# Grouped attention: row maxima one pair ahead, the shift as a fourth score product, the exponential straight from PSUM, two heads on two row halves

**Profiler page.** The page is one execution under the profiler, slowest core; times in us unless marked ns, Lnnn a source line. Parts: engine busy times, 40 slices in busy tenths (PEclk is TensorE's granted clock), DMA queues, the critical chain, the costliest instruction groups (busy, mean ns, idle before and its releaser), DMA issues. The chain is left out here.

```text
span 5285.1 us, 83408 instructions
## 1 busy us (share of the span) xinstructions
PE 4743.3 (90%) x29848; PEld 3522.9 (67%) x29848; DVE 3856.2 (73%) x5212; ACT 3187.4 (60%) x4815; POOL 2611.7 (49%) x1723
## 2 busy tenths in 40 slices
PE   6999999999977899699999969775999999999987
PEld 5777777777756677456666659554777777777766
DVE  5898898889874333567776646335988899898874
ACT  5777777777752445356665620234777777777762
POOL 3777777777751322111111142002777777777761
PEclk9999999999988999799999979997999999999998
DMA  1000000000000000222222200111000000000000
GB/s 53 7 1 7 7 1 7 7 7 1 1 17 16 12 0 0 50 40 44 44 49 41 30 34 0 66 44 37 2 6 7 7 1 7 7 7 1 1 4 29
DMA packets 34995, 92.96 MB, mean 18 GB/s; under 512 B 12896, under 2 KB 22368, under 8 KB 33504
## 3 DMA queue, kind: packets, MB, share of 16 engines
q1 hardware_dynamic: 34656, 88.47, 7.5%
HBM read 55.80 MB, written 2.10 MB: 11 GB/s over the span
## 5 line engine op out<-in xcount | busy, mean ns | idle before, releaser
L736 POOL TENSOR_TENSOR L_attn_sums<-L_attn_sums,L_attn_probs 128x1024 f32<-128x1024 f32 x512 | 1226.5, 2396 | 93.1 <-POOL L_attn_sums L736 70.0
L1010 ACT ACTIVATE L_attn_probs<-L_attn_ps_s,L_attn_bias_now 128x512 f32<-128x512 f32 x1664 | 1103.7, 688 | 122.0 <-PE L_attn_ps_s L773 101.6
L914 DVE TENSOR_TENSOR L_attn_ps_x<-L_attn_probs,L_attn_ps_x 128x512 f32<-128x512 f32 x1408 | 979.0, 695 | 156.5 <-ACT L_attn_probs L1010 112.5
L926 DVE TENSOR_TENSOR L_attn_probs<-L_attn_probs,L_attn_ps_x 128x3072 f32<-128x3072 f32 (+2 forms) x384 | 933.6, 2459 | 86.0 <-PE L_attn_ps_x L822 86.0
L1016 ACT ACTIVATE L_attn_probs<-L_attn_probs 128x3072 f32<-128x3072 f32 (+2 forms) x384 | 775.2, 2052 | 141.5 <-DVE L_attn_probs L926 138.3
L809 PE MATMUL L_attn_ps_u<-L_attn_probs,L_attn_v_sb 128*64 128x256 f32 (+1 forms) x6656 | 776.3, 384 | 0.0
L771 PE MATMUL L_attn_ps_s<-L_attn_g_hi,L_attn_ctx_hi 128*128 128x512 f32 x1664 | 712.7, 428 | 43.8 <-ACT L_attn_probs L1010 40.6
L1536 ACT ACTIVATE L_cross_probsT<-L_cross_ps_st 128x512 f32<-128x512 f32 (+1 forms) x832 | 491.9, 597 | 339.2 <-PE L_cross_ps_st L1280 321.1
L773 PE MATMUL L_attn_ps_s<-L_attn_g_hi,L_attn_ctx_lo 128*128 128x512 f32 x1664 | 665.6, 400 | 0.0
L772 PE MATMUL L_attn_ps_s<-L_attn_g_lo,L_attn_ctx_hi 128*128 128x512 f32 x1664 | 665.0, 400 | 0.0
L1418 DVE TENSOR_REDUCE L_cross_part<-L_cross_ps_s 128x1 f32<-128x804 f32 x512 | 497.3, 992 | 212.5 <-PE L_cross_ps_s L1267 210.0
(11 more groups left out here) (285 smaller groups left out, 9000.5 us busy)
## 6 DMA issues: line engine op xcount, KB each, us to landing
L_cross_kx<-A SPq DMA_DIRECT2D x256, 100.5 KB, 2.8
L_attn_ctx_in<-in_ctxT SPq DMA_DIRECT2D x16, 804.0 KB, 4.3
memory_ctx<-in_ctx SPq DMA_DIRECT2D x8, 832.0 KB, 5.9
Bw<-in_ctxT SPq DMA_DIRECT2D x8, 804.0 KB, 4.6
memory_ctxT<-in_ctxT SPq DMA_DIRECT2D x8, 804.0 KB, 4.3
A<-in_L_mlp_w SPq DMA_DIRECT2D x4, 1024.0 KB, 5.9
X<-in_x SPq DMA_DIRECT2D x1, 2048.0 KB, 8.3
L_norm_wq<-in_L_w_wq SPq DMA_DIRECT2D x2, 1024.0 KB, 7.8
```

Source lines behind the costliest of these rows:

```text
L736: pool.tensor_tensor(both, both, p[:, k:k + 2, :], ALU.add).then_inc(added_up, 1)
L914: dve.tensor_tensor(high[:, :] if k == KT - 1 else ps_x[:, :], tile, ps_x[:, :], ALU.max).then_inc(maxed, 1)
L926: dve.tensor_tensor(s, s, ps_x[:, :].unsqueeze(1).to_broadcast([P, count, W]), ALU.subtract).then_inc(shifted, 1)
L1010: act.activation(probs[j % 2][:, k, :], ps_s[(KT * j + k) % 4][:, :], ACT.Identity, bias=bias_now[:, k:k + 1]).then_inc(taken, 1)
```

**Timings so far.**

| What | Before |
|---|---|
| time, median of three | 5295.35 us |
| span of the profiled execution | 5285.1 us |
| TensorE, VectorE, ScalarE, GpSimd busy over the span | 4743.3 us (90%), 3856.2 (73%), 3187.4 (60%), 2611.7 (49%) |
| first and last score product (L771) | start at 63.3 us and 5114.5 us |
| from 528 to 660 us (132 us): TensorE, VectorE, ScalarE, GpSimd busy | 126.74, 117.29, 95.95, 100.83 us |
| granted TensorE clock in that stretch | 0.99 |
| GpSimd, split of one pair's weights (L710 and L713, 128x512) | 0.633 and 1.296 us |

**Task.**

```python
scale = DIM_HEAD ** (-0.5)
qn = layernorm(x, ln_q_g, ln_q_b)
q = qn @ Wq * scale
kv = media @ Wkv
k, v = jnp.split(kv, 2, axis=-1)
split_heads = lambda t: t.reshape(t.shape[0], t.shape[1], HEADS, DIM_HEAD).transpose(0, 2, 1, 3)
q, k, v = (split_heads(q), split_heads(k), split_heads(v))
sim = jnp.einsum('bhid,bhjd->bhij', q, k)
neg_inf = jnp.finfo(sim.dtype).min
sim = jnp.where(media_mask[:, None, None, :], sim, neg_inf)
attn = jax.nn.softmax(sim, axis=-1)
out = jnp.einsum('bhij,bhjd->bhid', attn, v)
out = out.transpose(0, 2, 1, 3).reshape(x.shape[0], x.shape[1], INNER)
attn_out = out @ Wo
x = x + jnp.tanh(attn_gate) * attn_out
```

**Change tried.** A score is now the product of keys and queries themselves, with 64 rows for each head: the high and low parts of the keys (`k_hi`, `k_lo`) of both heads of a pair lie on the two row halves of the partitions. Per tile there are four products of 256 columns for each head, the fourth of which subtracts the row maximum (`minus` against `top_rows`), so that ScalarE takes the exponential straight from PSUM with the mask as bias. The products of head 0 of one tile alternate with those of head 1 of the tile before. The maxima come from a product of the high parts alone, one pair ahead: eight rounds (`sight`, `largest`) in tiles 2 to 9, with queries on the partitions and 402 keys in the columns, where VectorE adds the mask row and reduces. The value product follows four tiles behind the scores, GpSimd adds tile after tile into one 512-column sum, and the probabilities live in a ring of 18 tiles. The product of Wq and Wk in the norm phase ahead is gone. In the diff the removed functions are left out where the code above shows them.

```diff
-        self.wq = ph.sb("wq", [width, heads, D])
-        self.wk = ph.sb("wk", [width, heads, C])
...
-        pe.wait_ge(self.loaded, 32)
-        for n, (h0, f) in enumerate(self.groups):
-            if n >= 4:
-                pe.wait_ge(self.copied, n - 3)
-            for i in range(4):
-                ins = pe.matmul(self.prod[n % 4][:, i * C:(i + 1) * C], self.wq[:, h0 + i, f * P:(f + 1) * P],
-                                self.wk[:, h0 + i, :], start=True, stop=True)
-            ins.then_inc(self.made, 1)
+        pass
...
+    RING = 18
+    PV_LAG = 4
+    ADDS = KT - 1
+    ROUNDS = 8
+    FIRST_ROUND = 2
+    assert HG == 2 and NJ == 8 and V_PARTS == 7 and KT == 13 and KT * P >= S_EVEN
+
+    FILLS_AT = [{4: 0, 7: 1, 10: 2}, {1: 3, 4: 4, 7: 5, 10: 6}]
+    FIRST_FILLS = {0: (0, 1), 1: (2, 3), 2: (4, 5), 3: (6,)}
...
+        ps_s = [ph.ps(f"ps_s{i}", [P, BANK]) for i in range(3)]
+        ps_x = [ph.ps(f"ps_x{i}", [P, BANK]) for i in range(2)]
         ps_u = ph.ps("ps_u", [P, BANK])
+        ps_m = [ph.ps(f"ps_m{i}", [P, BANK]) for i in range(2)]
...
+            def add_up(J, t):
+                g = KT * J + t
+                total = sums[J % 2]
+                if t == 1 and J >= 2:
                     pool.wait_ge(sums_made, J - 1)
                     pool.sem_inc(pool_passed, 1)
+                if t > 1:
+                    pool.wait_ge(added_up, ADDS * J + t - 1)
                     pool.sem_inc(pool_passed, 1)
+                pool.wait_ge(exped, g + 1)
+                pool.tensor_tensor(total, probs[:, (g - 1) % RING, :] if t == 1 else total, probs[:, g % RING, :],
+                                   ALU.add).then_inc(added_up, 1)
...
+            def make_k(J, c):
+                wait_spare(("k", J, c))
+                pe.wait_ge(wqk_ready, J + 1)
+                pe.wait_ge(ctx_ready, J // NJ + 1)
+                out = spare(("k", J, c))[:, 0:CHUNK]
+                pe.matmul(out, wqk_hi[:, 2, :], ctx_hi[:, chunk(c)], start=True, stop=False)
+                pe.matmul(out, wqk_hi[:, 2, :], ctx_lo[:, chunk(c)], start=False, stop=False)
+                pe.matmul(out, wqk_lo[:, 2, :], ctx_hi[:, chunk(c)], start=False, stop=True).then_inc(k_made, 1)
...
+            def sight(J, r):
+
+                c, t = r // 2, r % 2
+                if r == 0:
+                    pe.wait_ge(q_ready, J + 1)
+                if t == 0:
+                    pe.wait_ge(k_ready, 4 * J + c + 1)
+                if ROUNDS * J + r > 0:
+                    pe.wait_ge(maxed, HG * (ROUNDS * J + r))
+                for i in range(HG):
+                    rows = slice(i * width, (i + 1) * width)
+                    ins = pe.matmul(ps_x[i][:, 0:CHUNK], q_hi[J % 3][rows, t * P:(t + 1) * P], k_hi[J % 2][rows, chunk(c)],
+                                    start=True, stop=True)
+                ins.then_inc(sighted, 1)
...
+            def turn_tops(J):
+                wait_spare(("tops", J))
+                pe.wait_ge(tops_ready, J + 1)
+                for t in range(2):
+                    ins = pe.transpose(spare(("tops", J))[:, t * P:(t + 1) * P], tops[:, t, :], st.ident[:, :])
+                ins.then_inc(turned, 1)
...
+            def score(g, i, term):
+
+                J, k = divmod(g, KT)
+                rows = slice(i * width, (i + 1) * width)
                 keys = slice(k * P, (k + 1) * P)
+                key, query = ((k_hi[J % 2][rows, keys], q_hi[J % 3][rows, :]), (k_hi[J % 2][rows, keys], q_lo[J % 3][rows, :]),
+                              (k_lo[J % 2][rows, keys], q_hi[J % 3][rows, :]), (minus[rows, :], top_rows[J % 2][rows, :]))[term]
+                return pe.matmul(ps_s[g % 3][:, i * Q:(i + 1) * Q], key, query, start=(term == 0), stop=(term == 3))
...
+            def scores(g):
+                J, k = divmod(g, KT)
+                if g < G_ALL:
+                    if k == 0:
+                        pe.wait_ge(k_ready, 4 * (J + 1))
+                        pe.wait_ge(q_ready, J + 1)
+                    if g >= 3:
+                        pe.wait_ge(exped, g - 2)
+                if g > 0:
+                    pe.wait_ge(first_scored, g)
+                for term in range(4):
+                    if g < G_ALL:
+                        if k == 0 and term == 3:
+                            pe.wait_ge(rows_ready, J + 1)
+                        first = score(g, 0, term)
+                        if term == 3:
+                            first.then_inc(first_scored, 1)
+                    if g > 0:
+                        ins = score(g - 1, 1, term)
+                if g > 0:
+                    ins.then_inc(scored, 1)
+
+            def pv(g):
+                J, k = divmod(g, KT)
+                pe.wait_ge(exped, g + 1)
+                if k == 0:
+                    pe.wait_ge(v_taken, V_PARTS * (J // 2 + 1))
+                    if J > 0:
+                        pe.wait_ge(u_copied, J)
+                w = min(P, S - k * P)
+                for i in range(HG):
+                    head = J % 2 * P + i * width
+                    ins = pe.matmul(ps_u[i * width:(i + 1) * width, 0:Q], v_sb[J // 2 % 2][0:w, k, head:head + width],
+                                    probs[0:w, g % RING, i * Q:(i + 1) * Q], start=(k == 0), stop=(k == KT - 1))
+                if k == KT - 1:
+                    ins.then_inc(pv_done, 1)
...
+            for J in range(J_ALL):
                 for k in range(KT):
+                    g = KT * J + k
+                    scores(g)
+                    if FIRST_ROUND <= k < FIRST_ROUND + ROUNDS and J + 1 < J_ALL:
+                        sight(J + 1, k - FIRST_ROUND)
+                    if g >= PV_LAG:
+                        pv(g - PV_LAG)
+                    if k == 0 and J + 1 < J_ALL:
+                        make_k(J + 1, 3)
+                    if J == 0 and k in FIRST_FILLS:
+                        for f in FIRST_FILLS[k]:
+                            make_v(0, f)
+                    if k == 3 and J >= 2:
+                        output(J - 2)
+                    if k in FILLS_AT[J % 2] and J // 2 + 1 < V_ALL:
+                        make_v(J // 2 + 1, FILLS_AT[J % 2][k])
+                    if k in (5, 8, 11) and J + 2 < J_ALL:
+                        make_k(J + 2, (5, 8, 11).index(k))
+                    if k == 6 and J + 2 < J_ALL:
+                        make_q(J + 2)
+                    if k == 9 and J >= 1:
+                        take_sums(J - 1)
+                    if k == 12 and J + 1 < J_ALL:
+                        turn_tops(J + 1)
...
+            def largest(J, r):
+                c, t = r // 2, r % 2
+                if J % NJ == 0 and r == 0:
+                    dve.wait_ge(row_ready, J // NJ + 1)
+                    dve.sem_inc(dve_passed, 1)
+                dve.wait_ge(sighted, ROUNDS * J + r + 1)
                 dve.sem_inc(dve_passed, 1)
+                for i in range(HG):
+                    dve.tensor_tensor_reduce(out=junk[i][:, :], in0=ps_x[i][:, 0:CHUNK], in1=mask_row[:, chunk(c)], scale=1.0,
+                                             scalar=-BIG, op0=ALU.add, op1=ALU.max,
+                                             accum_out=part[:, t, i, c:c + 1]).then_inc(maxed, 1)
+
+            def join_tops(J):
+                dve.wait_ge(maxed, HG * ROUNDS * (J + 1))
+                dve.sem_inc(dve_passed, 1)
+                if J > 0:
+                    dve.wait_ge(turned, J)
+                dve.tensor_reduce(tops[:, :, :].rearrange("p t (h c) -> p t h c", h=HG)[:, :, :, 0], part[:, :, :, :], AX_X,
+                                  ALU.max).then_inc(tops_ready, 1)
+
+            def k_low(J, c):
+                dve.wait_ge(k_hi_ready, 4 * J + c + 1)
+                dve.tensor_tensor(k_lo[J % 2][:, chunk(c)], spare(("k", J, c))[:, 0:CHUNK], k_hi[J % 2][:, chunk(c)].bitcast(F32),
+                                  ALU.subtract).then_inc(k_ready, 1)
+
...
+            def make_row(b):
+                dve.wait_ge(row_loaded, 16 * (b + 1))
+                dve.tensor_scalar(mask_row[:, :], mask_bytes[:, :].bitcast(U8), MASKED, -MASKED, ALU.mult,
+                                  ALU.add).then_inc(row_ready, 1)
...
+            for J in range(J_ALL):
+                j = J % NJ
+                if j == NJ - 1 and J + 1 < J_ALL:
+                    make_row(J // NJ + 1)
+                for k in range(KT):
+                    if FIRST_ROUND <= k < FIRST_ROUND + ROUNDS and J + 1 < J_ALL:
+                        largest(J + 1, k - FIRST_ROUND)
+                    if k == 0 and J + 1 < J_ALL:
+                        k_low(J + 1, 3)
+                        if j == NJ - 2 and J + 2 < J_ALL:
+                            split_context(J // NJ + 1)
+                    if k == 3 and J >= 2:
+                        add(J - 2)
+                        if (J - 2) % NJ == NJ - 1:
+                            take_statistics((J - 2) // NJ)
+                    if k in (5, 8, 11) and J + 2 < J_ALL:
```

(167 more changed lines are left out.)

442 lines of the change are left out of this document (167 added, 275 removed).

**Effect.** New time over old: 1.1103, so slower.

The changed kernel takes 5877.66 us, the median of four runs (5856.65 to 5901.59), against 5294.29 us of before beside it: a ratio of 1.1103, with a 95% interval of 1.1062 to 1.1143. It is 583 us slower, and the time lies above the predicted range.

The account below looks back on a forecast made before the run. TensorE was taken to set the pace: 15 to 16 us for eight rounds with VectorE plus about 8 us for five other steps, about 24 us a pair, 1.5 us more, 128 times, near +190 us: 5,480 us, range 5,080 to 5,720.

Parts of the forecast that it names:

- changes counted in five steps out of thirteen: In the five steps of a pair without a look, changing between row halves, column halves and full array costs 0.2 us a step.
- The eight steps with a look: Eight rounds of a look and two VectorE reductions in a pair, with some delays, put at 15 to 16 us.
- the five others: The steps of a pair without a look, put at about 8 us of TensorE, changes of shape included.
- The rounds with VectorE: Each look in a pair: TensorE 0.45 us, two VectorE reductions 1.32 us, handing over 0.1 us, together 1.87 us.
- TensorE's sum: TensorE's products for one pair add up to 20.4 us, 2 less than now; not expected to be reached.
- TensorE as the bound: In both attention phases TensorE sets the pace, busy about 96% of 22.45 us a pair; only that moves the time much.
- the overlap of the two row halves: Score products on two row halves overlap as those on column halves do, so a pair's scores cost 6.2 us.
- the kernel came out slower: The whole kernel slower than before, chance 0.62, by about 1.5 us a pair, near +190 us.
- Its twelve adds: GpSimd's dependent adds in a pair, 1.47 + 0.19 us each, 19.9 us; with splits 22.4, close to today's pace.

**Why the prediction had the side right and the size wrong.**

**The outcome and its cause.** The changed kernel is 583 us slower, 5877.66 against 5294.29 us, because TensorE, which sets its pace, changes the shape of its array 36.2 times in a pair of heads instead of 5.6 times, at about 0.155 us a change. (The shape is the part of the array that a product uses: row halves for scores and looks, column halves for the value product, the full array for keys, values, query and output.) That makes 30.6 x 0.155 = 4.7 us, where the pair grew by 4.53 us (22.84 to 27.37). It was shown by taking the changes away: with scores, looks and value product all on the full array, in as many time slots (130.5 against 130.6) and with the same waits, the kernel took 5259.73 us; with the scores and looks alone on the full array it took 5652.39 us, and both gave about the same price for a change (0.155 and 0.152 us). The halved number of products and weight loads isn't the reason: with half of the split array mostly unused and the changes left, a pair took 26.30 us at the full clock, against 26.47 us for the same pairs of the changed kernel.

**The step that failed: changes counted in five steps out of thirteen.** A pair has thirteen steps, one for each tile of keys, and eight of them hold a look. The prediction priced the changes at 0.2 us a step, a figure for which it had no row, and only in the five steps without a look; in the eight others it let them vanish behind a wait for VectorE. In the trace there is no such wait to hide in: TensorE waited for VectorE's reductions 38 times and 59.5 us in the whole program. Nearly every step passes from scores on row halves to a value product on column halves, and ten of thirteen go on to the full array and from there back to row halves. The edge costs on both sides: the last product of a run holds the next shape off (0.2 us instead of 0.12), and the second product of a run comes 0.22 us after the first, which fits a first weight load that isn't hidden. Measured, it is 36.2 x 0.155 = 5.6 us a pair; the prediction had 1 us. The eight steps with a look took 18.5 us a pair in the mean, where the prediction had 15 to 16, and the five others 8.9 us, where it had 8.

The Trainium skill, TensorEngine Tiling (Array Packing), under Key Properties, says that a change of tiling mode drains TensorE while a change of the tile alone doesn't, and that different tiles work in parallel. This case agrees: a price of 0.155 us a change of shape, scores on the two row halves that alternate without a gap and overlap in pairs (four pairs in 0.47 us, the time of four products on the full array); that the price is a drain isn't shown by itself.

**The rounds with VectorE: not the bound.** The prediction put one round, a look and two reductions by VectorE, at 1.87 us, with 0.66 us for a reduction. One takes 0.573 us, and the read of its accumulator overlaps the next, so that the two take 1.07 us with their reads. But TensorE's own work from one look to the next came to 2.34 us in the median, so it mostly arrived after VectorE was done. With the reductions cut to 64 columns, 719 us less work, the kernel took 5809.12 us, 69 us less. The estimate was sound as a floor of the round; what failed was to take the floor for the time without adding up TensorE's step beside it. With the changes gone the step came down to 1.79 us, and only there did the rounds begin to hold TensorE (134.7 us of waits).

**TensorE's sum: a saving that was hardly there.** The prediction set 20.4 us of product slots against the pair's 22.4 us and read 2 us of room. One is a bare sum, the other a pace with waits and changes in it. Freed of changes at 0.155 us, an estimate, the pair was 22.0 us before and is 21.8 us after: row halves save 3.0 us on scores at the pure pitch (13 tiles, 0.47 instead of 0.70 us each), but looks (8 x 0.18 = 1.4 us), keys (12 x 0.18 = 2.2 us) and query (6 x 0.12 = 0.7 us) came in, where only the products for `g` (1.5 us) and part of the turns of the maxima went. With one of the four score products left out the kernel took 5714.30 us, 163 us less, so the product that subtracts the maximum isn't free, but it can't be the main cause.

**What held.** TensorE as the bound, the overlap of the two row halves, and that nothing is gained from emptying VectorE and ScalarE: they went from 73% and 60% to 53% and 47% of the span, and the time rose. That the kernel came out slower was also forecast, but by luck: the loss was worked out from rounds that weren't the bound, and without the changes of shape the kernel is about level with the one before (5259.73 us).

**GpSimd.** Its twelve adds were put at 1.47 us each; eleven of them took 1.29 us and the first 1.48, and the eleven waited 901 us for exponentials. It was busy for 86 of 132 us and not the bound.

**What stays open.** How the 0.155 us divides between draining the old shape and loading the first weights of the new one wasn't tried; the starts only show some on either side of the edge. The value product wasn't tried in longer runs of tiles with the results kept, so how much of the loss can be had back with a useful kernel isn't known.

**What to carry to other kernels.**

Splitting the array doubled the rate of products with 64 rows here (two of 256 columns in the 0.12 us of one), but going from one shape to another has a price: count the passes from one shape to another in the inner loop and price each like a small product (here 0.155 us, more than the 0.117 us of a 256-column product) before counting the gain. Interleaving tile by tile what before ran in long blocks cost few waits here and many changes of shape. When the busiest engine has no idle time, look at the starts of its instructions at the edges between kinds of work; a busy share near 100% (131.61 of 132 us here) hides such gaps.

**What the runs showed of the hardware beyond that.**

The granted clock of TensorE fell from 2.4 to 1.2 GHz seven times in each attention phase, in the changed kernel as in the one with half of the split array mostly unused, each time during a pause of TensorE of 2.7 us or up to 2.1 us behind it. The pause comes once in eight pairs, where a look waits for VectorE, which is splitting the next context. The two kernels differ in how soon the clock came back: in the changed kernel after 3.4 or 6.8 us, in the one with an unused half after 17 to 324 us, though TensorE worked on without a break. These rows are the pause ahead of the stretch of 307 us in that kernel (timeline of TensorE, idle time in brackets), then a pause of the changed kernel and the windows behind it:

```profile
1219.34 0.45 PE L852 MATMUL L_attn_ps_x<-L_attn_k_hi,L_attn_q_hi 64*128 64x402 f32 x1 [2.73 <-DVE L_attn_part L980]
...
472.37 0.45 PE L852 MATMUL L_attn_ps_x<-L_attn_k_hi,L_attn_q_hi 64*128 64x402 f32 x2 [2.71 <-DVE L_attn_part L978]
...
472.95:479.78 6.83, 6.83 (x30) 3.98 (x26) 2.85 (x9) 1.07 (x2) 3.50 (x3) 0.50 0.27 105
479.78:694.82 215.04, 211.78 (x1733) 133.16 (x1732) 117.17 (x325) 111.87 (x186) 140.22 (x120) 1.00 0.02 4
```

Behind the pause at 1219.34 us the clock stayed at 0.50 for 307 us, with TensorE busy for 307.20 us of it, and a pair took 46.6 us instead of 26.2 us at the full clock (medians). Over both phases the changed kernel kept 0.988, the other 0.79 and 0.77. Why the clock came back late isn't shown by these runs. A run that takes work away from TensorE is therefore read stretch by stretch at one level of the clock.
